# Graph attention layer on one core: the row gathers of a chunk go in three turns, each behind the landing of the one ahead

## What was changed

The turns of a chunk are now three: tiles 0 to 7, 8 to 14, and the rest (6 or 7 tiles). Ahead of tiles 8 and 15 POOL waits until all gathers of the chunk issued so far have landed (`gathered[u]`, which each gather raises by 16). The waits for VectorE's phases are gone; the wait for `meta_in[u]` stays, and with it the tie to the chunk five back. All chunks, the first ones too, go through one loop. The `sem_inc` on `gather_turns` behind each wait stays.

```diff
--- before.py
+++ after.py
@@ -20,8 +20,7 @@
 CHUNKS = EPP // T
 U = 5
 ITERS = CHUNKS // U
-TURN = T // 5
-AHEAD = 2
+TURNS = (8, 15)
 BLOCK = 5
 BPC = T // BLOCK
 N_BLOCKS = N_EDGES // BLOCK
@@ -475,26 +474,17 @@
 
             pool.wait_ge(table_out, 16)
             pool.wait_ge(node_rows_out, 16)
-            def gather_chunk(i, u, first):
-                c = i * U + u - AHEAD
-                phases = ((picked, count(c * PICKS + 2)), (picked, count(c * PICKS + 4)), (picked, count(c * PICKS + 7)),
-                          (msg_added, count(c + 1)), (sums_ready, count(c + 1)))
-                pool.wait_ge(meta_in[u], (i + 1) * 16)
-                pool.sem_inc(gather_turns, 1)
-                for k, (phase, reached) in enumerate(phases):
-                    if not first:
-                        pool.wait_ge(phase, reached)
-                        pool.sem_inc(gather_turns, 1)
-                    for t in range(k * TURN, min((k + 1) * TURN, T - TS[u])):
+            with pool.Fori(0, ITERS) as i:
+                for u in range(U):
+                    pool.wait_ge(meta_in[u], (i + 1) * 16)
+                    pool.sem_inc(gather_turns, 1)
+                    for t in range(T - TS[u]):
+                        if t in TURNS:
+                            pool.wait_ge(gathered[u], i * (16 * (T - TS[u])) + 16 * t)
+                            pool.sem_inc(gather_turns, 1)
                         nc.gpsimd.indirect_dma_start(
                             gath[u][:, t, :], None, table_dram,
                             bass.IndirectOffsetOnAxis(ap=meta_sb[u][:, t:t + 1], axis=0)).then_inc(gathered[u], 16)
-
-            for u in range(U):
-                gather_chunk(0, u, u < AHEAD)
-            with pool.Fori(1, ITERS) as i:
-                for u in range(U):
-                    gather_chunk(i, u, False)
 
             for u in range(U):
                 pool.wait_ge(stored[u], 16 * ITERS + 1)
```

## What the kernel has to compute

```python
h = jnp.maximum(_layernorm(x, axis=-1), 0.0)
xl = jnp.einsum('ni,nio->no', h, hetero_w[node_type]) + hetero_b[node_type]
ete = _lrelu(edge_type_emb[edge_type])
eae = _lrelu(edge_attr @ edge_attr_w)
alpha = _lrelu(jnp.concatenate([xl[dst], xl[src], ete, eae], axis=-1) @ att_w)
alpha = jnp.exp(alpha - segment_max(alpha, dst)[dst])
alpha = alpha / (segment_sum(alpha, dst)[dst] + 1e-16)
msg = jnp.concatenate([xl[src], eae], axis=-1) @ lin_w * alpha
out = x + segment_sum(msg, dst)
```

## Where the time went without the edit

| | |
|---|---|
| time, median of 3 runs | 4093.56 us (4091.28 to 4095.5) |
| profiled execution: its own time | 4099.31 us |
| profiled execution: span, first to last instruction | 4097.4 us |
| busy PE / DVE / ACT / POOL, us | 3075.6 / 2535.5 / 878.5 / 3102.9 |
| chain that ended last, by engine | POOL 60%, issue 18%, PE 13%, DVE 4%, DMA 3% |

### Its profile

How to read it: one execution, slowest core, us unless ns; L and a number is a source line. 1 busy time by engine, 2 the same in 40 slices (tenths; PEclk the granted TensorE clock), 3 DMA queues, 4 the chain that set the end, 5 groups by cost and what they waited for, 6 DMA issues and landing times.

```text
span 4097.4 us, 65909 instructions
## 1 busy us (share of the span) xinstructions
PE 3075.6 (75%) x21563; PEld 1838.6 (45%) x21563; DVE 2535.5 (62%) x6672; ACT 878.5 (21%) x2080; POOL 3102.9 (76%) x2793
## 2 busy tenths in 40 slices
PE   5498877877887787787787787887887878878710
PEld 4254444444444444444444444444444444544400
DVE  5786656666666566566665665665656656656535
ACT  2032222222222222222221221221222222222100
POOL 0777777777777777777777777777777777777757
PEclk9699998998999998988998998998998988999955
DMA  5332222222222222222232232222222222222122
GB/s 172 108 91 60 76 60 61 74 61 71 64 60 75 60 63 72 60 67 69 61 75 60 60 76 60 66 70 60 75 61 60 76 60 62 74 61 73 29 59 71
DMA packets 187872, 284.25 MB, mean 69 GB/s; under 512 B 74956, under 2 KB 142782, under 8 KB 186752
## 3 DMA queue, kind: packets, MB, share of 16 engines
q1 hardware_dynamic: 72864, 159.20, 12.9%
q0 software_dynamic: 90368, 55.56, 10.0%
q10 hardware_dynamic: 24288, 64.79, 4.3%
HBM read 207.03 MB, written 72.29 MB: 68 GB/s over the span
## 4 chain that ended last, share of the span: by engine, by line
POOL 60%; issue 18%; PE 13%; DVE 4%; DMA 3%; POOLq 1%; SPq 0%; ACT 0%; DVEq 0%; ACTq 0%
POOL gath L489 58%; PE ps_misc L692 8%; PE ps_pick L704 2%; DMA gath<-table_dram,meta 1%; POOL hib L529 1%; PE ps_msg L736 1%; PE ps_attr L713 1%; PE ps_misc L659 1%; DVE dscore L1069 1%; DVE h L1056 0%; POOL hi_f L529 0%; POOL dst_f L529 0%; POOL node_buf L529 0%; DVE dst_f L1035 0%; DVE node_buf L1116 0%
## 5 line engine op out<-in xcount | busy, mean ns | idle before, releaser
L489 POOL DMA_INDIRECT gath<-table_dram,meta x2675 | 2992.7, 1119 | 924.1 <-issue 804.0
L692 PE MATMUL ps_misc<-parts,dst_f 128*128 128x462 bf16 x9450 | 2078.6, 381 | 53.7 <-DVE h L1056 45.2
L692 PEld LDWEIGHTS ps_misc<-parts,dst_f 128*128 128x128 bf16 x9450 | 948.1, 102 | 1073.6 <-issue 233.6
L1116 DVE TENSOR_TENSOR node_buf<-gath,ps_msg 128x495 f32<-128x495 f32 x125 | 83.7, 670 | 1141.3 <-DMA gath<-table_dram,meta 1141.3
L704 PE MATMUL ps_pick<-s_dst,onehot 122*128 122x128 bf16 x9375 | 638.4, 224 | 173.1 <-DVE dscore L1069 136.8
L704 PEld LDWEIGHTS ps_pick<-s_dst,onehot 122*128 122x128 bf16 x9375 | 568.7, 100 | 265.6 <-DVE dscore L1069 196.3
L1069 DVE TENSOR_REDUCE dscore<-ps_pick 128x4 f32<-128x512 f32 x875 | 530.5, 626 | 77.8 <-PE ps_pick L704 76.9
L589 ACT ACTIVATE wts<-args 128x50 f32<-128x50 f32 x125 | 30.7, 246 | 2432.2 <-DVE args L1140 2432.2
L748 PE MATMUL ps_msg<-hi_f 128*128 128x98 bf16 x625 | 62.3, 249 | 521.7 <-DVE node_buf L1118 521.6
L1035 DVE TENSOR_SCALAR dst_f<-dst_f,part_group 128x128 bf16<-128x128 f16 x1750 | 356.8, 281 | 1.2 <-DMA dst_f<-sel_code_dram 1.1
L1056 DVE TENSOR_TENSOR h<-ps_misc,sel_mask 128x462 f32<-128x462 f32 x450 | 285.9, 635 | 72.5 <-PE ps_misc L692 58.8
(11 more groups left out here) (230 smaller groups left out, 1356.5 us busy)
## 6 DMA issues: line engine op xcount, KB each, us to landing
hib<-digit_dram SPq DMA_DIRECT2D x125, 612.5 KB
rows_dram<-rows ACTq DMA_DIRECT2D x125, 437.5 KB
gath<-table_dram,meta POOLq DMA_INDIRECT x2675
attr<-edge_attr_t_in SPq DMA_DIRECT2D x125, 200.0 KB, 5.4
dst_f<-sel_code_dram SPq DMA_DIRECT2D x125, 128.0 KB, 5.7
hib<-digit_dram SPq DMA_DIRECT2D x250, 50.0 KB
rows_dram<-gath ACTq DMA_DIRECT2D x1, 8575.0 KB, 45.7
hib<-digit_dram SPq DMA_DIRECT2D x250, 25.0 KB
```

Source lines behind the costliest of these rows:

```text
L489: nc.gpsimd.indirect_dma_start(gath[u][:, t, :], None, table_dram, bass.IndirectOffsetOnAxis(ap=meta_sb[u][:, t:t + 1], axis=0)).then_inc( ...
L692: last = nc.tensor.matmul(ps_sel[:, j % 2, 0:VW * GN], sel_onehot[:, g, j * P:(j + 1) * P], parts[:, k, g, :], start=(g == 0 and k == 0), ...
```

## Timing with the edit

Slower: a run takes 16.8% more time than it did.

With the change the kernel takes 4782.43 us (4773.39 to 4790.46, 8 runs) against 4094.58 us (4091.28 to 4097.29, 8 runs): the ratio is 1.1678 with a 95% interval of 1.1666 to 1.1691, 688 us slower. The profiled execution spans 4781.6 us, 684.2 us more than the one of before.

A forecast was written before the change was run, and what follows sets the result against it. The prediction took POOL's gathers to bound the chunk loop. It summed 4093.6 - 14 (ties removed) + 375 (landing waits) - 65 (shorter gathers) to about 4390 us, with a range of 4310 to 4470 us.

The forecast's parts named there:

- That POOL bounds the loop: Chunk loop: POOL's gathers, 2992.7 us busy plus 804.0 us of issue between them, set the pace at 30.4 us a chunk.
- the ties to VectorE's phases hardly ever hold POOL: POOL's waits for VectorE's phases: removing them gives little, the one visible hold being 14.27 us at chunk 2's start.
- a wait costs a landing of 2.33 us plus 0.4 us for wake-up and issue: Both landing waits of a chunk: next gather starts after 2.75 us instead of 1.25, 250 times, +375 us.
- the upper end of the predicted range: Landing waits: 4470 us, reached if each wait costs 1.8 us.
- some of it comes back: First wait of a chunk, near VectorE's bf16 group: standing POOL cannot be slowed, 0.5 us a chunk, 65 us back.
- The way to the other side: Long gathers: a backlog of outstanding gathers causes them, short turns clear it, all 468 us go, about 3987 us; faster: 0.05.

## Afterwards

### Why the prediction was right in direction and wrong in size

The main cause of the 688 us is that GpSimd (POOL), whose gathers pace the chunk loop, now stands still 250 times until a gather has landed, and that 125 of these waits, the ones ahead of tile 8, fall into a burst of bulk DMA traffic: SyncE's loads for the chunk five ahead and ScalarE's store of rows. There the idle time is 5.23 us in the mean, ahead of tile 15 it is 2.27 us. Without any wait between gathers the kernel took 4080 us, with the wait ahead of tile 15 alone 4316 (one run), with both 4782: the waits ahead of tile 8 bring 466 us, the others 236. With the loads of the burst held back some 26 us, until VectorE had added the next chunk's messages, and nothing else changed, the first wait fell to 2.43 us and the kernel from 4782 to 4463 us; with that wait put ahead of tile 4, out of the burst, the kernel took 4502 us. In the last four chunks of the changed kernel itself, where no loads are left, the wait ahead of tile 8 cost 2.12 to 3.16 us.

- **That POOL bounds the loop, so that a pause on it reaches the end: right.** POOL's idle time rose by 843.9 us and its busy time fell by 157.7; the sum, 686 us, is the difference of the spans (684 us) within 2 us.
- **That the ties to VectorE's phases hardly ever hold POOL, and that taking them away is worth 14 us: right.** With the ties gone and no wait in their place the kernel took 4080.14 us, 14.8 us less than the kernel before, measured beside it (4094.89 us).
- **That a wait costs a landing of 2.33 us plus 0.4 us for wake-up and issue, 1.5 us more than an ordinary gather, 250 times, 375 us in all: wrong, and this is the step that failed.** The figure of 2.33 us came from the chain at the kernel's end, where no loads run any more, and was applied to every wait. For the wait ahead of tile 15 the landing was right (2.28 us in the chunk that was read); the 0.4 us was 0.77. With only that wait left in, the kernel took 4316 us (one run), 236 us over the kernel without waits: 1.9 us each and not 1.5, which is above the 1.8 us that gave the upper end of the predicted range. For the wait ahead of tile 8 the landing itself took 5.26 us in that chunk, and the pause came to 5.23 - 0.30 = 4.93 us in the mean, 616 us over 125 chunks where the sum had about 187. With what was measured for each term the sum comes out: 4094.6 - 14.8 + 616 + 245 (the waits ahead of tile 15) - 158 (shorter gathers) = 4783 us, against 4782.
- **That some of it comes back, because a POOL that stands still isn't slowed by VectorE: right in kind, put at 65 us, measured 157.7.** VectorE's group of bf16 operations, which now runs while POOL stands still ahead of tile 8, had cost about 1 us in every chunk where the prediction had 0.5: the ninth and the tenth gather of a chunk fell from 1.52 and 1.48 us in the mean to 1.01 and 1.02, which is 121 of the 157.7 us. The long pause wasn't needed for it: with the loads held back and the pause down to 2.43 us, the gathers together still took 134.5 us less than before.
- **The way to the other side, that the long gathers come from a backlog of gathers that short turns clear: wrong.** The sixth and seventh gather of a chunk still take 1.62 and 2.04 us in the mean (1.60 and 2.03 before), beside VectorE's multiplication and running sum. And with the first wait put ahead of tile 4, a gather that was only the fourth behind a landing wait still took 2.49 us beside the bf16 group.

The burst could have been read before the run. Windows of the kernel before, around the loads of one chunk (start and end, length in us, busy us of PE, PEld, DVE, ACT and POOL with their instructions, granted clock, DMA busy share, GB/s), have it at 89 to 92%:

```profile
2020.00:2024.00 4.00, 3.90 (x38) 2.54 (x37) 3.97 (x5) 1.07 (x1) 3.38 (x3) 1.00 0.06 9
2024.00:2026.00 2.00, 2.00 (x12) 0.96 (x10) 2.00 (x7) 1.39 (x4) 1.70 (x2) 1.00 0.89 255
2026.00:2028.00 2.00, 2.00 (x18) 1.17 (x16) 1.88 (x9) 2.00 (x9) 1.70 (x2) 1.00 0.90 259
2028.00:2030.00 2.00, 2.00 (x24) 1.60 (x22) 1.99 (x5) 0.25 (x1) 1.39 (x3) 1.00 0.92 256
2030.00:2034.00 4.00, 3.88 (x42) 3.26 (x41) 3.21 (x11) 0.00 (x0) 3.09 (x4) 1.00 0.24 49
```

The profile's row of 40 slices shows the DMA engines at two tenths in nearly every slice, an average over burst and quiet; where the first wait was to stand (the ninth gather started at 2025.21 us) the share is nine tenths. Before, nobody waited for the gathers of those microseconds until the chunk's last one had landed, some 14 us later.

The Trainium skill, page "DMA: Bandwidth & Descriptors", section "Issuing engines are not separate DMA queues", says that DMAs started by the scalar, sync or gpsimd engine run on the same 16 DMA engines and interleave, whichever engine started them. The trace agrees: a gather issued by POOL landed in 5.26 us beside SyncE's loads and ScalarE's store, and in 2.28 us without them. The Trainium skill, page "GPSIMD Engine Reference", section "1. Specifications", says that POOL shares its SBUF interfaces with VectorE, and that VectorE's operations with two SBUF inputs are among those that contend; the gathers of 1.62 and 2.06 us beside VectorE's multiplication (1.67 us) and running sum (1.93 us), each with two inputs in SBUF, agree.

What stays open is how the burst delays the gather, by its place in a queue or by the share of bandwidth left to it: no run tells these apart. Nor was the store of rows moved alone, so what it adds beside the loads isn't known; with the loads held back and the store in place, the first wait was in the mean 0.15 us longer than the second (2.43 against 2.28 us).

### What to carry to other kernels

Price a wait for a DMA by the landing time at the very moment at which it stands, not by one from a quiet stretch: look at windows of 2 us around it, since a mean DMA share of 0.2 can hide bursts of 0.9. On the engine that bounds the loop, a landing wait between transfers that don't depend on each other only adds its round trip, here 1.9 us each even on quiet DMA engines; if one is needed, put it outside the burst, which was worth 280 us here.

### What the runs showed of the hardware that was not expected

- In the chunk that was read, a gather of 128 rows landed 2.28 us after its start on quiet DMA engines (busy share 0.12), and 5.26 us after it with the engines 83 to 88% busy with bulk loads and a store.
- Behind both waits of that chunk, 0.77 us passed from the landing until the next gather started, against 0.30 us between gathers that don't wait.
- A pause on GpSimd during VectorE's long operations is partly free: of the first wait's pauses of 616 us, about 140 came back as shorter gathers (POOL's gathers busy for 2835.0 us with both waits, 2976.3 us with the second alone, one run).
